# Two softmax-attention layers: probabilities times values without the hi/lo split, four heads in quarters of the array

**Trace summary.** One profiled execution on the slowest core, in us unless ns is written; L12 is line 12 of the kernel. 1 busy time (PEld: TensorE's weight loads), 2 busy tenths in 40 slices (PEclk: granted clock), 3 DMA queues, 4 the chain that ended last, 5 costly groups with the idle time before them and its releaser, 6 DMA issues. The chain is left out here.

```text
span 2767.6 us, 48693 instructions
## 1 busy us (share of the span) xinstructions
PE 2336.5 (84%) x13550; PEld 1908.5 (69%) x13551; DVE 2088.9 (75%) x3911; ACT 1474.2 (53%) x2771; POOL 1129.2 (41%) x1117
## 2 busy tenths in 40 slices
PE   3888888885899999998973777757999999998993
PEld 2555555554677777777972565646888888888993
DVE  5777777775899999995445677776888888886443
ACT  2333333332677778776542323323777777776662
POOL 3222222223455555553543333342444454543443
PEclk9899999996899999999996888867999999999996
DMA  6100000001100000001221000010000000000223
GB/s 245 53 0 0 0 0 0 0 0 43 38 10 9 9 8 7 9 9 41 76 82 45 0 0 0 0 51 33 10 8 9 6 9 6 9 7 17 67 71 109
DMA packets 66056, 75.76 MB, mean 27 GB/s; under 512 B 8950, under 2 KB 59638, under 8 KB 65014
## 3 DMA queue, kind: packets, MB, share of 16 engines
q1 hardware_dynamic: 52540, 52.84, 5.9%
q0 software_dynamic: 9216, 19.94, 2.2%
q10 hardware_dynamic: 4224, 2.10, 0.3%
HBM read 52.83 MB, written 35.00 MB: 32 GB/s over the span
## 5 line engine op out<-in xcount | busy, mean ns | idle before, releaser
L833 DVE TENSOR_REDUCE neg_max<-psum 128x1 f32<-128x512 f32 (+3 forms) x1024 | 430.2, 480 | 80.5 <-PE psum L1046 77.4
L848 DVE TENSOR_TENSOR p_lo<-probs,p_hi 128x896 fp32r<-128x896 f32 (+1 forms) x512 | 467.9, 953 | 15.8 <-ACT p_hi L563 13.9
L556 ACT ACTIVATE probs<-psum 128x384 f32<-128x384 f32 (+1 forms) x768 | 362.3, 526 | 143.9 <-PE psum L1074 84.6
L440 POOL TENSOR_SCALAR qm<-q,head_mask 16x512 fp32r<-16x512 f32 x256 | 186.6, 739 | 529.5 <-ACT q L535 331.7
L563 ACT ACTIVATE p_hi<-probs 128x896 fp32r<-128x896 f32 (+1 forms) x512 | 376.8, 791 | 0.8
L1044 PE MATMUL psum<-k,qm 96*128 96x256 f32 (+2 forms) x1024 | 327.8, 402 | 35.9 <-DVE neg_max L833 20.1
L1092 PE MATMUL psum<-p_hi,vs 128*128 128x256 f32 (+2 forms) x1024 | 340.2, 343 | 5.2 <-DVE p_lo L848 4.9
L1067 PE MATMUL psum<-qm,k 128*128 128x256 f32 (+2 forms) x1024 | 327.1, 364 | 0.0
L431 POOL TENSOR_SCALAR qm<-q,head_mask 96x512 fp32r<-96x512 f32 x256 | 277.6, 1087 | 95.9 <-DVE q L793 81.9
L1094 PE MATMUL psum<-p_lo,vs 128*128 128x256 f32 (+2 forms) x1024 | 307.9, 323 | 0.0
L487 POOL DMA_INDIRECT y_rows<-o_t,to_row x160 | 154.8, 968 | 209.5 <-ACT o_t L631 182.3
(11 more groups left out here) (271 smaller groups left out, 5676.0 us busy)
## 6 DMA issues: line engine op xcount, KB each, us to landing
xs<-sorted SPq DMA_DIRECT2D x84, 144.0 KB
probs<-y_rows SPq DMA_DIRECT2D x32, 256.0 KB, 3.1
wup<-l_wup SPq DMA_DIRECT2D x2, 2048.0 KB, 7.9
wdn<-l_wdn SPq DMA_DIRECT2D x2, 2048.0 KB, 7.8
y_rows<-o_t,to_row POOLq DMA_INDIRECT x160, 2.2
stage<-l_wup SPq DMA_DIRECT2D x17, 128.0 KB, 2.2
x_res<-L_attn_x ACTq DMA_DIRECT2D x8, 256.0 KB, 6.7
sorted<-tok,place POOLq DMA_INDIRECT x128
```

What stands on the lines that cost most here:

```text
L440: pool.tensor_scalar(qm[96:112, h % QM, :], q4[96:112, gr, :].bitcast(F32), g["head_mask"][96:112, h:h + 1], 1.0, ALU.mult, ALU.mult).then ...
L556: act.activation(probs[:, h % 2, at:at + n], bank[c][:, lo:lo + n], ACT.Exp, scale=float(HD) ** -0.5).then_inc(s["probs"].sem, 1)
L833: dve.tensor_reduce(neg_max[:, i, 96 + h:97 + h], src[:, lo:lo + n], AX.X, ALU.max, negate=True).then_inc(s["neg_max"].sem, 1)
L848: dve.tensor_tensor(p_lo[:, h % 2, lo:end_at], probs[:, h % 2, lo:end_at], p_hi[:, h % 2, lo:end_at].bitcast(F32), ALU.subtract)\
```

**Timings so far.**

| what | before |
|---|---|
| median time of 3 runs | 2774.21 us |
| the profiled execution: its time, its span | 2769.34 us, 2767.6 us |
| TensorE busy (PE) | 2336.5 us, 84% |
| VectorE busy (DVE) | 2088.9 us, 75% |
| ScalarE busy (ACT) | 1474.2 us, 53% |
| GpSimd busy (POOL) | 1129.2 us, 41% |

**Task.**

```python
x = x + softmax_attention(xn) * silu(moe(xn))      # xn = layernorm(x), in layers 1 and 3

def _L3_attn_ref(x, Wq, bq, Wk, bk, Wv, bv, Wo, bo):
    ...
    Q, K, V = (proj(Wq, bq), proj(Wk, bk), proj(Wv, bv))
    scores = jnp.einsum('bhnd,bhmd->bhnm', Q, K) / jnp.sqrt(jnp.float32(dk))
    scores = scores + power_law_mask(N, DECAY_SCALE)[None, None]
    attn = jax.nn.softmax(scores, axis=-1)
    out = jnp.einsum('bhnm,bhmd->bhnd', attn, V)
    out = out.transpose(0, 2, 1, 3).reshape(B, N, D)
    return out @ Wo + bo
```

**Change tried.** In layers 1 and 3 the probabilities stay in full float32, and `p_hi`, `p_lo` and the split of the values go. Eight heads' probabilities are held. The values of a head take 32 stationary columns (8 values, a column of ones, zeros); four heads' products go to the four quarters of the output's partitions, a key block after a head's scores. The last key block is 128 columns wide and not 256. ScalarE copies a group's output out of PSUM, TensorE transposes it, VectorE divides by the denominators with tokens on the partitions, and TensorE transposes the divided outputs once per sequence. In `max_scores` and `scores` the products of a head come first and the masks after them. At the end of a layer four pairs of buffers replace two, a partition's tokens lie next to each other in memory, and the store of x moves into layer 3's end stage. The last sequence's outputs are finished after the experts' first tiles have begun.

```diff
-CHUNKS = [(0, 512, 0), (0, 384, 512), (128, 384, 1024)]
-PW = 1408
-PV_AT = [(0, 0, 0), (1, 128, 512), (3, 256, 896), (2, 256, 1152)]
+CHUNKS = [(0, 512, 0), (0, 384, 512), (128, 384, 896)]
+PW = 1280
+PV_AT = [(0, 0, 0, 0), (1, 128, 512, 1), (3, 384, 896, 2), (2, 256, 1024, 2)]
...
-        vs = sb("vs", [P, 2, NB, 4, P], F32R)
+        vs = sb("vs", [P, 2, NB, 4, 32], F32)
-        probs = sb("probs", [P, 2, PW], F32)
-        p_hi = sb("p_hi", [P, 2, PW], F32R)
-        p_lo = sb("p_lo", [P, 2, PW], F32R)
+        probs = sb("probs", [P, RH, PW], F32)
...
             halves = y_rows[0:Y_ROWS, :]
-                .rearrange("(w k i p) c -> w k p i c", w=2, k=B, p=P)
+                .rearrange("(w k p i) c -> w k p i c", w=2, k=B, p=P)
             for k in range(B):
-                if k >= 2:
-                    sync.wait_ge(gate, k - 1)
+                if k >= 4:
+                    sync.wait_ge(gate, k - 3)
...
+            if layer == 3:
+                for k in range(B):
+                    store(k)
+                sync.wait_ge(stored, 16 * B)
...
-                for k, (lo, end_at) in enumerate(HALVES):
-                    act.wait_ge(s["probs"].sem, s["probs"].now(b, 3 * h + 2 + k))
-                    if k == 0:
-                        act.wait_ge(s["pv"].sem, s["pv"].now(b, h - 1))
-                    act.activation(p_hi[:, h % 2, lo:end_at], probs[:, h % 2, lo:end_at], ACT.Copy)
...
-            def lower(b, h):
-                for k, (lo, end_at) in enumerate(HALVES):
-                    dve.wait_ge(s["p_hi"].sem, s["p_hi"].now(b, 2 * h + k + 1))
-                    dve.tensor_tensor(p_lo[:, h % 2, lo:end_at], probs[:, h % 2, lo:end_at],
-                                      p_hi[:, h % 2, lo:end_at].bitcast(F32), ALU.subtract)
...
             def normalise(k, gr):
+                heads = bank[6 + gr % 2][:, :].rearrange("p (i j e) -> p i j e", i=NB, j=4)
+                dve.wait_ge(s["uT_ps"].sem, s["uT_ps"].now(k, gr + 1))
+                dve.reciprocal(den[:, :, :].unsqueeze(3), heads[:, :, :, HD:HD + 1])
+                dve.tensor_tensor(o_tok[:, :, 32 * gr:32 * gr + 32]
+                                  .rearrange("p i (j e) -> p i j e", j=4), heads[:, :, :, 0:HD],
+                                  den[:, :, :].unsqueeze(3).to_broadcast([P, NB, 4, HD]), ALU.mult)
...
             def max_scores(k, h, ahead, parts):
                 for part, pieces in enumerate(MAX_PARTS):
                     out = turn(k - ahead, parts, "max", ahead, h, part)
+                    outs.append(out)
                     for i, lo, n in pieces:
                         n = max(n, 256)
                         pe.matmul(out[:, lo:lo + n], qm[0:96, h % QM, i * P:(i + 1) * P],
-                                  k4[0:96, gr, 0:n], start=True, stop=False)
+                                  k4[0:96, gr, 0:n], start=lo == 0, stop=False)
+                for out, pieces in zip(outs, MAX_PARTS):
+                    for i, lo, n in pieces:
                         last = pe.matmul(out[:, lo + i * P:lo + (i + 1) * P], g["ident_bf"][:, :],
                                          g["causal_q"][:, :], start=False, stop=True)
                     last.then_inc(s["max_ps"].sem, 1)
...
-            def times_values(k, h):
-                for n, (kb, q0, at) in enumerate(PV_AT):
-                    w = T - q0
-                    pe.wait_ge(s["p_lo"].sem, s["p_lo"].now(k, 2 * h + 1 + n // 2))
-                    pe.matmul(bank[6 + par][:, q0:T], vs[:, par, kb, h % 4, :],
-                              p_hi[:, h % 2, at:at + w], start=h % 4 == 0 and n == 0, stop=False)
-                    last = pe.matmul(bank[6 + par][:, q0:T], vs[:, par, kb, h % 4, :],
-                                     p_lo[:, h % 2, at:at + w], start=False, ...)
+            def times_values(k, gr, n):
+                kb, q0, at, c = PV_AT[n]
+                pe.wait_ge(s["probs"].sem, s["probs"].now(k, 3 * (4 * gr + 3) + c + 1))
+                for j in range(4):
+                    last = pe.matmul(bank[6 + gr % 2][32 * j:32 * j + 32, q0:T],
+                                     vs[:, gr % 2, kb, j, :],
+                                     probs[:, (4 * gr + j) % RH, at:at + T - q0], start=n == 0,
+                                     stop=n == 3)
                 last.then_inc(s["pv"].sem, 1)
+            def outputs_T(k, gr):
+                pe.wait_ge(s["u_sb"].sem, s["u_sb"].now(k, gr + 1))
+                for i in range(NB):
+                    last = pe.transpose(bank[6 + gr % 2][:, i * P:(i + 1) * P],
+                                        u_sb[:, i * P:(i + 1) * P], g["ident"][:, :])
```

More of the change, by code:

```diff
@@ L195 @@
 Y_ROWS = 2 * B * T
+UP_AT = (2, 4)
 QK_AT = {8: 0, 12: 1, 15: 2}
@@ L316, in softmax_layer @@
         wqk_raw = flat[:, 0:2 * 4 * P]
[L317 to L320, removed]
+        y_two = [[flat[:, 3072 + (2 * n + w) * 512:3584 + (2 * n + w) * 512]
+                  .rearrange("p (i c) -> p i c", i=NB) for w in range(2)] for n in range(4)]
+        gate_of = [flat[:, 7168 + n * 512:7680 + n * 512] for n in range(4)]
+        upd_of = [flat[:, 9216 + n * 512:9728 + n * 512] for n in range(2)]
         xr = [flat[:, 1024 + n * 512:1536 + n * 512] for n in range(2)]
[L323 to L326, removed]
+        s = signals(sems, layer, qk_ps=8, qk_hi=8, qk_lo=8, qm=16, v_ps=1, v_f=1, vs=4,
+                    max_ps=48, neg_max=64, maxT=4, max_t=4, qm_max=16, s_ps=48, probs=48, pv=16,
+                    u_sb=4, uT_ps=4, den=4, o_tok=4, oT_ps=1, o_T=1, s_ps_out=1, s_tok=1, xnT_ps=1,
+                                        xn_b=1, xnT=1, xnT_hi=1, xnT_lo=1)
         f = {k: Signal(sems, f"{k}_{layer}", n, lead=RING + 1) for k, n in
@@ L336, in softmax_layer @@
              "upd x_done").split()]
-        y_in = [y_in0, y_in1]
+        y_in = [y_in0, y_in1] + [sems.new(f"y_in{n}_{layer}") for n in (2, 3)]
+        stored = sems.new(f"stored_{layer}")
         sorted_rows, y_rows = g["sorted"][layer], g["y_rows"]
@@ L415, in _ @@
                                    ALU.pow).then_inc(rs, 1)
-            pool.wait_ge(wqk_split, 1)
-            pool.memset(probs[:, 0:2, 896:1024], 0.0).then_inc(setup, 1)
+            fills = [(k4[96:P, :, :].bitcast(F32), 1.0), (qm[96:P, :, :].bitcast(F32), 0.0),
+                     (neg_max[:, :, :], 0.0), (scan[0][:, 0:16, :], 0.0), (scan[1][:, 0:16, :], 0.0),
+                     (vs[:, :, :, :, :], 0.0), (vs[:, :, :, :, HD:HD + 1], 1.0)]
+            for n, (tile, value) in enumerate(fills):
+                if n:
+                    pool.wait_ge(setup, n)
+                else:
+                    pool.wait_ge(rs, 2)
+                pool.memset(tile, value).then_inc(setup, 1)
             def block_in(k):
@@ L536, in max_to_sbuf, with outputs_in, out_T @@
                                ACT.Copy).then_inc(s["max_t"].sem, 1)
-            def denominator(k, gr):
-                rows = slice(64, 128) if gr % 2 == 0 else slice(0, 64)
+            def outputs_in(k, gr):
                 act.wait_ge(s["pv"].sem, s["pv"].now(k, 4 * gr + 4))
[L543 to L548, removed]
+                act.wait_ge(s["uT_ps"].sem, s["uT_ps"].now(k, gr))
+                act.activation(u_sb[:, :], bank[6 + gr % 2][:, :], ACT.Copy)\
+                    .then_inc(s["u_sb"].sem, 1)
+            def out_T(k):
+                act.wait_ge(s["oT_ps"].sem, s["oT_ps"].now(k, 1))
+                act.wait_ge(s["s_ps_out"].sem, s["s_ps_out"].before(k, 1))
+                act.activation(o_T[:, :], bank[7][:, :], ACT.Copy).then_inc(s["o_T"].sem, 1)
             def exps(b, h):
@@ L888, in body @@
                         values(b + 1)
-                    if h == 14 and nxt:
-                        group_values(b + 1, 0)
             body(-1, False, False, True)
@@ new lines, in scores @@
+                for c, kb, lo, n in blocks:
+                    if kb != 2:
+                        pe.wait_ge(s["probs"].sem, s["probs"].now(b, 3 * (h - 1) + c + 1))
+                    pe.matmul(bank[c][:, lo:lo + n], k4[:, gr, kb * P:(kb + 1) * P],
+                              qm[:, h % QM, T - n:T], start=lo == 0, stop=False,
+                              skip_group_check=True)
+                for c, kb, lo, n in blocks:
+                    if power_law:
+                        at = 0 if kb == 3 else P
+                        pe.matmul(bank[c][:, lo:lo + n], g["ident_r"][:, :],
+                                  g["decay_hi"][:, at:at + n], start=False, stop=False,
+                                  skip_group_check=True)
+                        last = pe.matmul(bank[c][:, lo:lo + n], g["ident_r"][:, :],
+                                         g["decay_lo"][:, at:at + n], start=False, stop=True,
+                                         skip_group_check=True)
+                    else:
+                        at = lo + (P if kb == 3 else 0)
```

(36 more changed lines are left out.)

198 lines of the change are left out of this document (78 added, 120 removed).

**Outcome.** New time over old: 0.9559, so faster.

The changed kernel takes 2650.64 us, the median of 4 runs (2645.03 to 2654.12), beside 2772.11 us for the kernel before on the same chip: ratio 0.9559, 95% interval 0.9534 to 0.9585. It is 121 us faster where 251 us were forecast; the time lies just above the forecast range of 2410 to 2650 us. The profiled execution has a span of 2647.3 us.

The account below looks back on a forecast made before the run. The prediction took VectorE to bound layer 1 and TensorE layer 3, with TensorE bounding both afterwards. It summed 2774 - 83 (layer 3) - 133 (layer 1) - 35 (end stages) = 2523 us, range 2410 to 2650.

Parts of the forecast that it names:

- TensorE becomes the bound in both layers.: Layers 1 and 3 attention: without both `p_lo` passes, 1.92 us a head, VectorE keeps some 2.4 us, so TensorE bounds both.
- The pace of layer 1: Layer 1 attention: falls from 4.44 to 3.4 us a head, saving 133 us.
- The loop of product, mask and row maximum: Layer 1: alternative to TensorE's own pace as the limit, lengthened by grouped masks; no separate size given.
- The product in quarters: TensorE's product with the values: 1280 columns for four overlapping heads, 1.3 us a group, 0.33 a head, against 1.3 before.
- 0.15 us a head for the new transposes and 0.15 for changing the array's division: TensorE, both layers: added costs of about 0.15 us a head for transposes and an estimated 0.15 for switching whole array and quarters.
- The net gain of 0.65 us a head on TensorE: TensorE: net saving 0.65 us a head, taking layer 3 to about 4.35 us, 128 heads, -83 us.
- Grouped masks as a danger for layer 1: Slower case, layer 1: grouped masks keep VectorE waiting, so layer 1 gains nothing.
- The ends: End stages, 68 us in layer 3: four buffers, longer memory runs and the earlier store save 35 us over both layers.
- The strongest way to a slower kernel: Quarters run serially, 1.3 us a head; layer 3 loses 0.3, layer 1 gains nothing: about 2800 us; chance of slower 0.05.

Follow-up runs that it names:

- the best order: Changed kernel with maxima transposes behind the next head's scores, in three of four such steps the values product (384-column block) before the next maxima products, fills first: 2591.16 us.
- Three orders: Changed kernel: transposes behind next head's scores, 2617.79 us; instead, maxima products before scores, 2624.14 us; the latter plus queries/keys projected before the values product and fills first, 2628.25 us.

**Why the forecast was right in direction and twice too large.**

The main cause of the outcome: VectorE's two passes for the rounding remainders of the probabilities, 1.92 us a head, are gone from layer 1, which VectorE bounded (busy 97% of its window before, 60% after), and the product of probabilities and values on TensorE went from 1.36 to 0.70 us a head, which layer 3, bound by TensorE, felt. By the stages of the two traces this made 69 us in layer 1 and 36 us in layer 3, 105 of the 121 us; no run put one of the two back alone. The gain stayed at half of the forecast mainly because of a wait that the shorter product and the grouped masks laid open: TensorE idles 0.31 us a head in both layers, 0.31 x 256 = 80 us, until VectorE has reduced the last row maxima of a group of four heads.

- **"TensorE becomes the bound in both layers."** This step failed. The argument compared the engines' sums a head (VectorE some 2.4 us, TensorE 3.4 and more), took the larger for the pace, and put a wait of TensorE for VectorE at nothing. The two depend on each other once a group: products for the maxima, their reduction on VectorE (1.68 us), their transposes on TensorE. Before, 1.36 us of products with the values lay under the reduction. Afterwards only the shortest key block, 0.42 us, lies there, and the masks, now behind all products, release VectorE later. Four runs show that this is the wait: with reductions over half the columns it fell from 0.31 to 0.15 us a head and the time by 52 us; with a longer block put in that step it fell to 0.21 and the time by 26 us, with the same work; with the masks of the maxima apart again it halved in layer 3, though TensorE paid the time back for the masks; with the order changed so that other work lies there, layer 3 lost nearly all of its idle time and the kernel took 2591 us, 59 us less than the change as made (some 6 of them from GpSimd's constant fills, which that run puts first in a layer).
- **The pace of layer 1, forecast 3.4 us, measured 3.93.** Of the difference 0.31 us is that wait. TensorE's work, by layer 3's prices for the same products, is 3.93 - 0.31 (wait) - 0.08 (idle at the maxima's banks) - 0.17 (1.16 and not 0.99 us for the maxima) = 3.37 us, so the sum of the work was about right. By the timeline 0.16 of the last two terms' 0.25 us lies in the steps in which these products wait for a bank that the projections share with them. The other 0.08 us is in every step: the first of these products takes 0.31 us from start to start in layer 1, behind bfloat16 masks, and 0.24 in layer 3, behind fp32r products. The loop of product, mask and row maximum had been named, but not given a price. What is left there was shortened (3.73 us a head in the best order), not removed, and its parts are not settled.
- **The product in quarters, forecast 0.33 us a head, measured 0.70 with the way back to the whole array.** The quarters overlap, as assumed: in another order, one quarter at a time, the same products took 2.27 us a head and the kernel 2968 us. The price of a column was mis-sized. Eight records of the experts' unsplit products in 1.06 us were read as eight products, at most 1.0 ns a column; the code makes four products of 128 columns there, so each float32 product leaves two records, and from start to start the four took 0.90 us, 1.76 ns a column. One quarter at a time measured 1.77 ns a column. In bfloat16, with half the records, the product took 0.29 us a head and the kernel 2588 us.
- **0.15 us a head for the new transposes and 0.15 for changing the array's division.** Neither term rested on a row of the kernel before. The transposes measured 0.14 us; the change of division, read from the starts of neighbouring products, some 0.2 us, about 0.1 of it going in and 0.09 coming back. No run changed the division alone.
- **The net gain of 0.65 us a head on TensorE** came out nearly right because errors cancelled. In layer 3 it is 0.59 us without the wait (5.02 - 4.74 + 0.31): less from the product, more from the output projection, which takes half the products (0.06), and from the grouped masks (0.08), which the sum did not hold.
- **Grouped masks as a danger for layer 1.** It was named for the slower case and is real: grouped in the kernel before, they made it 25 us slower. After the change VectorE has room, and they cost nothing clear of noise in sum: with the masks apart for the maxima the kernel took 2646 us. Two effects cancel there: grouped masks save 7 and 4 us over the heads of the two layers, and with them the layers' starts are 7 and 4 us longer.
- **The ends, forecast -35 us, measured -16 for all that lies outside the two attention stages.** The 68 us that the forecast took for the end of layer 3 hold 23 us of the experts' last tiles; the end stage itself took 28 us and the store 16. By the stages of the two traces, the store moved into the last end stage gave 9 us and the earlier start of the experts 7 us in each layer. The end stage shrank by 2 to 3 us a layer, of which 1.0 and 1.7 us were lost again with two buffers in place of four: four buffers ended VectorE's waiting for transfers, but then its update runs beside GpSimd's product and takes 1.75 us for 0.69. And each layer's start grew by 6 to 7 us, which the forecast did not see. With the masks of the maxima apart the starts took 59 and 62 us again, with GpSimd's constant fills put back first 62, so the grouped masks account for most of it. How much of that comes through TensorE's clock is open: a start that no run had changed took 63.7 us at a granted clock of 0.65 in its second half and 66.4 us at 0.54.
- **The strongest way to a slower kernel**, quarters that do not overlap, did not occur. Its price of 1.3 us a head was too low for the same reason as above: one quarter at a time took 2.27 us.

**What to carry to other kernels.**

When a product on the critical engine is shortened, look for what ran hidden beneath it: list, for each result that goes to another engine and comes back, how much work lies between sending and needing it, before and after. Engine sums a head bound the pace from one side only; a burst of 1.68 us on an engine that is about half idle left TensorE idle for 80 us here, of which the best order tried won back some 50. Where the wait comes once a group, a new order adds no work: put the longest independent piece into the gap, and check that the moved work does not ask for a bank that another engine still empties. Three orders that did not check this met a new wait.

**What the runs showed of the hardware that was not expected.**

Unsplit float32 products left two records each and cost 1.77 ns a column in quarter-wide stationary blocks and 1.76 on the whole array, where fp32r columns took 0.12 us for 256, 0.47 ns a column; four quarters side by side brought it to 2.79 us for 4 x 1280 columns, 0.54 ns a column.

VectorE's addition of two SBUF operands, 0.69 us alone, took 1.75 us when GpSimd's product of two SBUF operands had started 0.38 us earlier, and ended 0.55 us after it. GpSimd's product had itself started within VectorE's addition before that one; it took 1.58 us where alone it took 1.26, and ended 1.13 us after that addition. The Trainium skill, "SBUF — State Buffer", section "SBUF: two separate sides", says that the two engines share a port pair that one of them holds for a whole instruction; the trace agrees in that whichever engine started second did all but some 0.13 us of its work after the other was done, in both directions.
